# Scale rows of the down weights from the sync engine's queue, and their zero points added inside the normed layer

### What is the reference?

```python
def dequantize(imatrix, scales, zeros, group_size, out_dtype):
    rs = jnp.repeat(scales, group_size, axis=0)
    rz = jnp.repeat(zeros, group_size, axis=0)
    return ((imatrix.astype(rs.dtype) - rz.astype(rs.dtype)) * rs).astype(out_dtype)
...
x = x + _L0_xattn_ref(ctx_4096, _layernorm(x), ctx_4096)
x = x + _L0_ffn_ref(_layernorm(x), ...)            # clusters; holds the branch
x = x + _L1_xattn_ref(_layernorm(x), ctx_4096, ...)  # the normed layer, a1
x = x + _L1_ffn_ref(...)
x = x + _L2_xattn_ref(...)                         # the rotary layer, a2
x = x + _L2_ffn_ref(...)
x = x + _L3_xattn_ref(...)
# _L3_ffn_ref: down weights are 1792 x 512, one row of scales and zeros per 128 rows
down_proj = dequantize(down_w, down_s, down_z, 128, dt)
x = x + jnp.dot(silu(x @ gate_proj) * (x @ up_proj), down_proj)
```

### Which lines change?

The scale rows are no longer issued by ScalarE. The sync engine issues them between its weight loads: those of the first three pairs before the load of `a1_wo1_0` and once the first queries are done, those of each later pair i before the load of `a1_wq(i+2)_0`. The zero additions are no longer issued together ahead of the branch: GpSimd issues the one of pair g in group g of the normed layer (0 to 5), behind its share of the softmax and ahead of its gate-and-up load, and VectorE waits for pair i's addition alone, when it scales pair i in group i+1.

```diff
--- before.py
+++ after.py
@@ -973,7 +973,6 @@
 
     def scalar(act):
         if not rotary:
-            beside.scalar(act, None)
             act.wait_ge(m.s_xT, turned(layer))
             for b in range(BATCHES):
                 act.activation(swapped[:, :, 1 - b, :], m.xT[:, :, b * C:(b + 1) * C], ACT.Copy).then_inc(s_swapped, 1)
@@ -1683,11 +1682,11 @@
         pool.dma_start(wd[:, t:t + 2, :].rearrange("p t n -> p (t n)"), minus_down[:, t * D:(t + 2) * D].to_broadcast([P, 2 * D]),
                        accum_op=ALU.add).then_inc(s_dz, 16)
 
-    def add_rest(pool):
-        minus_kept(pool)
-        pool.wait_ge(s_down, 16 * (QT - FIRST) // 2)
-        for t in range(FIRST, QT, 2):
-            add_down(pool, t)
+    def add_rest(pool, i):
+        if i == 0:
+            minus_kept(pool)
+            pool.wait_ge(s_down, 16 * (QT - FIRST) // 2)
+        add_down(pool, FIRST + 2 * i)
     ph.add_rest = add_rest
 
     def load_gate_up(pool, i):
@@ -1703,20 +1702,19 @@
     def scale_row(t):
         return m.d["f3_down_scale_rows"][t:t + 1, :].to_broadcast([P, D])
 
-    def load_scales(act, i, buffers):
+    def load_scales(sp, i, buffers):
 
         if i >= 3:
-            act.wait_ge(s_wd, 2 * (i - 2))
+            sp.wait_ge(s_wd, 2 * (i - 2))
         for j in range(2):
-            act.dma_start(buffers[j][:, :], scale_row(FIRST + 2 * i + j)).then_inc(s_scale[i % 3], 16)
+            sp.dma_start(buffers[j][:, :], scale_row(FIRST + 2 * i + j)).then_inc(s_scale[i % 3], 16)
     ph.load_scales = load_scales
 
     def scale_down(ve, i, j, buffers):
 
         t = FIRST + 2 * i + j
-        if t == FIRST:
-            ve.wait_ge(s_dz, 16 * (QT - FIRST) // 2)
         if j == 0:
+            ve.wait_ge(s_dz, 16 * (i + 1))
             ve.wait_ge(s_scale[i % 3], 32 * (i // 3 + 1))
         ve.tensor_tensor(wd[:, t, :], wd[:, t, :], buffers[j][:, :], ALU.mult).then_inc(s_wd, 1)
     ph.scale_down = scale_down
@@ -1893,21 +1891,24 @@
             quantised.load_zeros(pool)
             latent.kv_loaded(pool, GROUPS - 1)
             quantised.load_down(pool)
-            quantised.add_rest(pool)
         beside_first.gpsimd = first_gpsimd
         beside_first.scalar, beside_first.vector_last = quantised.keep_minus, quantised.minus_kept
 
         def latent_gpsimd(pool, g):
+            if g < QT // 2 - 1:
+                quantised.add_rest(pool, g)
             if g < QT // 2:
                 pool.wait_ge(m.group_sems["kv"], g + 1)
                 quantised.load_gate_up(pool, g)
         beside_latent.beside = latent_gpsimd
 
-        def latent_load(act, g):
-
-            for i in range(3) if g is None else [g + 1] if 2 <= g <= QT // 2 - 3 else []:
-                quantised.load_scales(act, i, first.staging[i % 3])
-        beside_latent.scalar = latent_load
+        def scales_between(pairs):
+            def load(sp):
+
+                sp.wait_ge(m.group_sems["q"], 1)
+                for i in pairs:
+                    quantised.load_scales(sp, i, first.staging[i % 3])
+            return load
 
         def latent_scale(ve, g, j):
             if 1 <= g < QT // 2:
@@ -1964,6 +1965,9 @@
             for layer in layers:
                 layer.sync(sp)
             m.stream.between[2] = latent.load_kv
+            m.stream.between[m.stream.at["a1_wo1_0"]] = scales_between(range(3))
+            for i in range(3, QT // 2 - 1):
+                m.stream.between[m.stream.at[f"a1_wq{i + 2}_0"]] = scales_between([i])
             m.stream.load(sp)
 
             sp.wait_ge(m.s_x, 1)
```

### Where does the old version spend its time?

How to read it: one execution, slowest core, us unless ns; L and a number is a source line. 1 busy time by engine, 2 the same in 40 slices (tenths; PEclk the granted TensorE clock), 3 DMA queues, 4 the chain that set the end, 5 groups by cost and what they waited for, 6 DMA issues and landing times.

```text
span 398.0 us, 4749 instructions; the slowest of 8 cores (389.9 to 398.0 us)
## 1 busy us (share of the span) xinstructions
PE 329.3 (83%) x1535; PEld 212.8 (53%) x1535; DVE 215.8 (54%) x635; ACT 124.9 (31%) x339; POOL 97.8 (25%) x118
## 2 busy tenths in 40 slices
PE   0698798758599999997689899999998799349994
PEld 0598556345356656554345455565554566238771
DVE  6747571233865565653473244354335688465774
ACT  3454212024234323332011212122123466206552
POOL 2241215010221001110002332221124198003452
PEclk9999689869699999999999899999999899857997
DMA  7999997983358799998457889999995663000000
GB/s 191 224 295 337 330 271 142 223 218 113 53 124 244 159 260 284 287 239 226 134 142 224 216 229 259 318 272 282 295 306 164 224 177 110 0 0 2 2 2 26
DMA packets 26067, 75.64 MB, mean 190 GB/s; under 512 B 3326, under 2 KB 4122, under 8 KB 26036
## 3 DMA queue, kind: packets, MB, share of 16 engines
q1 hardware_dynamic: 17712, 56.39, 45.7%
q0 software_dynamic: 6080, 15.29, 20.6%
q10 hardware_dynamic: 2244, 3.59, 3.3%
HBM read 78.61 MB, written 0.32 MB: 198 GB/s over the span
## 4 chain that ended last, share of the span: by engine, by line
PE 67%; DVE 15%; ACT 6%; issue 5%; POOL 3%; ACTq 2%; DMA 1%; DVEq 0%
PE bank L1161 14%; PE bank L1272 14%; PE bank L1189 6%; PE bank L1261 4%; PE bank L1233 4%; PE bank L718 3%; PE bank L912 2%; ACTq L1711 2%; PE bank L1202 2%; DVE sb_f_gate L1796 2%; ACT sb_qT L1771 2%; PE bank L1247 2%; PE bank L748 1%; PE bank L706 1%; PE bank L54 1%
## 5 line engine op out<-in xcount | busy, mean ns | idle before, releaser
L1161 PE MATMUL bank<-sb_weights,sb_x_normed_turned 128*128 128x512 f32 x128 | 64.4, 635 | 0.7 <-ACT sb_x_normed_turned L318 0.7
L1272 PE MATMUL bank<-sb_weights,sb_heads 128*128 128x512 f32 x128 | 57.7, 594 | 0.8 <-DVE sb_heads L1147 0.8
L945 POOL TENSOR_TENSOR sb_probs<-sb_probs,sb_a_rtotal 128x256 f32<-128x256 f32 (+1 forms) x16 | 10.7, 670 | 143.2 <-DVE sb_a_rtotal L1138 143.2
L1272 PEld LDWEIGHTS bank<-sb_weights,sb_heads 128*128 128x128 f32 x128 | 23.1, 190 | 24.1 <-issue 22.9
L1161 PEld LDWEIGHTS bank<-sb_weights,sb_x_normed_turned 128*128 128x128 f32 x128 | 23.8, 202 | 20.8 <-issue 19.6
L1013 ACT ACTIVATE sb_qT<-bank 128x512 f32<-128x512 f32 x16 | 9.6, 597 | 71.6 <-PE bank L1202 71.6
L1147 DVE COPY sb_heads<-bank 128x512 f32<-128x512 f32 x16 | 11.1, 691 | 32.8 <-PE bank L1261 32.8
L232 POOL TENSOR_TENSOR sb_weights_low<-sb_weights,sb_weights_high 128x384 fp32r<-128x384 f32 (+2 forms) x18 | 23.3, 1317 | 15.7 <-ACT sb_weights_high L224 15.5
L1822 PEld LDWEIGHTS bank<-sb_f_x_part,sb_wide_weights 128*128 128x128 bf16 x336 | 22.3, 106 | 7.4 <-issue 3.6
L1822 PE MATMUL bank<-sb_f_x_part,sb_wide_weights 128*128 128x128 bf16 x336 | 23.4, 234 | 0.7 <-ACT sb_f_x_part L1760 0.7
L232 DVE TENSOR_TENSOR sb_weights_low<-sb_weights,sb_weights_high 128x640 fp32r<-128x640 f32 (+2 forms) x18 | 20.0, 1134 | 4.5 <-ACT sb_weights_high L224 4.0
(11 more groups left out here) (269 smaller groups left out, 633.7 us busy)
## 6 DMA issues: line engine op xcount, KB each, us to landing
sb_weights<-in_a_w SPq DMA_DIRECT2D x72, 512.0 KB, 9.6
sb_wide_weights<-in_a_w SPq DMA_DIRECT2D x8, 512.0 KB, 12.8
sb_wide_weights<-in_f_down POOLq DMA_DIRECT2D x7, 512.0 KB, 11.1
sb_wide_weights<-f_minus_down_zeros POOLq DMA_DIRECT2D x7, 512.0 KB, 12.8
sb_wide_weights<-in_f_gate_up POOLq DMA_DIRECT2D x7, 512.0 KB, 9.8
sb_wide_weights<-f_minus_gate_up_zeros POOLq DMA_DIRECT2D x7, 512.0 KB, 10.8
sb_weights<-in_f_down SPq DMA_DIRECT2D x5, 512.0 KB, 6.1
sb_weights<-in_f_gate SPq DMA_DIRECT2D x4, 512.0 KB, 5.5
```

What stands on the lines that cost most here:

```text
L1161: last = pe.matmul(q_ps[g][:, :], m.xT[:, k, :], w[:, i * D:(i + 1) * D], start=(k == 0), stop=(k == KT - 1))
L1272: last = pe.matmul(y_ps[:, :], o[:, h, :, :].rearrange("p b r -> p (b r)"), w[:, c], start=(g == 0 and h == 0), stop=(g == G - 1 and h == ...
```

### How fast was the old version?

| what | before |
|---|---|
| median time | 399.95 us (399.46 to 400.95) |
| profiled execution, its time | 399.99 us |
| its span, slowest core | 398.0 us (cores 389.9 to 398.0) |
| mean granted TensorE clock | 0.930 on that core |
| PE busy | 329.3 us (83%) |
| DVE / ACT / POOL busy | 215.8 / 124.9 / 97.8 us |
| chain that ended last, by engine | PE 67%, DVE 15%, ACT 6%, issue 5%, POOL 3%, ACTq 2% |
| chain that ended last, L1711 (scale rows issued by ScalarE) | ACTq 2% |
| software DMA queue (GpSimd's) | 15.29 MB, 20.6% of the 16 engines' span |

### What did the forecast say?

The prediction took the changed stretch as bound by TensorE's chain, with VectorE limiting the gain. From 399.95 us it took off 7 us and added 3 us for the additions: 396.0 us, range 389.5 to 403.5 us.

### Faster or slower?

The edit saved 1.3% of the run time.

The changed kernel took 396.82 us in the median beside 400.45 us for the kernel before in the same session, and the ratio is 0.9868, with a 95% interval of 0.9824 to 0.9911. Both kernels have some executions in which one die runs at a lower granted clock (here one each, of 415.19 and 421.45 us), and every ratio of this document is taken from the other executions alone, so it need not be the quotient of the medians. The change makes the kernel faster by 0.9 to 1.8%.

What follows compares the result with a forecast made beforehand.

Steps and rivals of the forecast that it cites:

- The wait for the copies: Head of the normed layer: the key product waits 5.53 us for ScalarE's copy of swapped tokens; 5.5 us counted as gain.
- about 1.5 us of lost clock: Key product's eight matmuls (3.78 us, later 1.73 us) and context product: time returning if the granted clock holds, 1.5 us counted.
- VectorE's norms: Head of the normed layer: VectorE, busy with the context's norm until 82.33 us before starting these queries, limits the gain.
- the 7 us: Head of the normed layer: forecast gain, 5.5 us for the wait and 1.5 us for the rest.
- twelve transfers ahead of the copies: Head of the normed layer: ScalarE issues twelve scale-row transfers before copying the swapped tokens, the copy starting at 83.04 us.
- The branch counted for nothing: Around the branch: six zero additions leave the crowded stretch, which may shorten the pauses; counted as nothing.
- The additions' landing: Normed layer: additions take 11 to 11.5 us against 10.6 us available; five groups grow 0.4 to 0.9 us, about 3 us.
- The lone addition: A later zero addition that took 10.6 us to land, the lower of two figures for estimating an addition's landing.
- The queue of the sync engine: Scale rows on the sync engine's queue are issued some 20 us ahead of use and should cost nothing.

### Why was the prediction right in its sum, and wrong in its terms?

**The outcome and its cause.** The prediction said 396.0 us and faster with a chance of 0.60; measured were 396.82 us, a ratio of 0.9868 (0.9824 to 0.9911). The main cause of the gain is that ScalarE no longer issues scale rows ahead of the copy of the swapped tokens: with this part alone the kernel took 395.36 us, a ratio of 0.9832 (0.9746 to 0.9919), and the other part alone, the additions moved into the layer, took 401.08 and 402.99 us beside 399.71 to 400.25 us for the kernel before. In the medians of eight cores the additions' move wins 4.6 us ahead of the first query transposes of the normed layer (about 3.7 us without a head start that this trace has from before the branch) and gives 4.6 us back inside the layer. That the forecast sum came so close is luck in part: a gain and a cost were both too small.

**The wait for the copies: right, but not what limited it.** The prediction took TensorE's wait of 5.5 us for the copies and about 1.5 us of lost clock as the gain, capped by VectorE's norms. With the scale rows moved alone the key product waits for nothing, takes 1.89 us instead of 3.78 us, and the first query transposes come 5.75 us earlier (medians of eight cores, 90.75 to 85.0 us); counted from the end of TensorE's pause at the branch, 13.9 us instead of 20.1 us. So the 7 us were about 1 us too many. The limit that the prediction named was not met here: it was to be VectorE's norms, but on six of eight cores the transposes wait for nothing, because TensorE, behind its own pause of 2.8 to 4.4 us, works through to them. VectorE became the limit only in the whole change, where TensorE's own pause is 0.7 us at most and the transposes wait 0.7 to 3.6 us for it. The prediction also spoke of twelve transfers ahead of the copies; the trace has six there, and six more in later groups, which leaves the wait and the sum as they were.

**The branch counted for nothing: a step that failed.** The prediction saw that six additions leave the stretch around the branch and gave that no value. Over the same 6 us the kernels before (core 4) and after (core 6) show this (busy time of PE, PEld, DVE, ACT and POOL, then granted clock, DMA share, GB/s):

```profile
66.00:72.00 6.00, 2.57 (x13) 1.97 (x12) 0.42 (x1) 0.76 (x2) 0.70 (x1) 1.00 1.08 214
```

```profile
66.00:72.00 6.00, 5.66 (x20) 3.38 (x19) 1.16 (x6) 1.48 (x4) 0.00 (x0) 1.00 0.10 16
```

Behind the branch every engine stands still for a while for no reason that the profile names. With the DMA engines at a share of 1.06 to 1.08, TensorE stood 2.8 to 5.2 us and VectorE 5.5 to 7.3 us; with the additions gone and the share at 0.02 to 0.38 (the eight cores), TensorE stood 0.3 to 0.7 us where a pause shows and VectorE 3.0 to 3.7 us. With only the additions moved VectorE stood 3.0 to 3.2 us, with only the scale rows moved 5.8 to 6.5 us, so the pause follows the additions. That was worth 4.6 us at the first transposes, or 3.7 us without the head start.

The traces' records of single DMA packets show what the pause waits for. The instructions come in packets of 8 KB on a queue of their own (the page's `q14 instruction`). In the changed kernel the first two of them start 0.2 to 0.35 us and 1.2 to 1.9 us after VectorE's pause begins, and VectorE goes on 1.8 to 1.9 us after the second started. In the kernel before, and in the one with the scale rows alone, where over 160 packets of GpSimd's queue (the additions) start in the first 3 us of the pause, the first instruction packet starts only after 2.7 to 3.9 us and the second after 3.8 to 5.4 us, and again VectorE goes on 1.8 to 1.9 us after the second (one core of the sixteen got a packet at 1.3 us and went on 1.8 us after its third). A packet itself takes no longer, about 0.3 us before and 0.3 to 0.6 us after. So it is the start of the instruction packets that comes late while the additions run. The Trainium skill offers a mechanism, in Runtime: NRT & Kernel Launch, section Instruction fetch mechanics: a taken branch to a page outside the window of instructions already fetched forces a DMA fetch before the engine goes on. The traces agree with it, with the fetch's packets starting 2.5 to 3.7 us later among the additions; which engine each packet served is not on record.

**The additions' landing: the right mechanism, too small, and only half of it.** The prediction said that an addition, issued behind GpSimd's share of the softmax and wanted 10.6 us later by VectorE, would be late by 0.4 to 0.9 us in each of five groups, 3 us in all. In the changed kernel VectorE waited 3.0 to 7.3 us a core, mostly in two groups (2.48 and 3.20 us on the slowest core, under 0.8 us in two others), and the stretch from the first transposes to the layer's end grew from 99.6 to 103.85 us. The term was 3 us and came to 4.25 us (the median stretch) or 4.8 us (the two marks against each other). What failed was the reading of the landing time as a property of the addition. The lone addition whose 10.6 us the prediction took as a floor was itself issued at 229.8 us in a stretch with a DMA share of 0.99. The landing time belongs to the stage as much: from 100 to 160 us the DMA engines carried this in the kernel before (core 4) and in the changed one (core 6), the last two columns being share and GB/s:

```profile
100.00:160.00 60.00, 54.32 (x211) 33.37 (x212) 37.87 (x125) 19.66 (x67) 9.82 (x12) 0.94 0.76 191
```

```profile
100.00:160.00 60.00, 54.25 (x206) 32.98 (x205) 34.40 (x111) 21.18 (x75) 12.04 (x15) 0.97 0.97 235
```

Over the eight cores the share was 0.76 to 0.89 before, 0.92 to 1.00 in the changed kernel and 0.87 to 0.94 with the scale rows moved alone. Two runs show the effect from both sides. Issuing each addition one group earlier ended VectorE's waits, but then TensorE waited 4.6 us (median core, up to 5.4 us) for streamed weights and the gain shrank to a ratio of 0.9943 (0.9901 to 0.9984). Sending the later scale rows to 16 partitions instead of 128, which leaves the other rows wrongly scaled and moves 1.4 MB less, cut the landing from about 10.4 to 8.6 us and VectorE's waits from 6.5 to 0.5 us, and the kernel took 393.51 us, a ratio of 0.9802 (0.9725 to 0.9880). With both edits neither engine waited, and the layer took 100.55 us. So what moving the additions costs is room on DMA engines that were nearly full: either the additions or the weights come late. Whether it is the bytes of the scale rows that weigh, or their form (one 2 KB row read again for every partition), was not separated.

**The queue of the sync engine: nearly free, as said.** The prediction gave the scale rows on that queue no cost. The first six issues took 3.5 to 6.1 us of a queue that had the time, and no core of the changed kernel or of the one with the scale rows alone waited for a weight or a scale row inside the layer. The bytes cost the same from either queue: the two hardware queues together moved 59.98 MB in 49.0% of the 16 engines' span before and in 49.1% with the scale rows alone (slowest cores). The Trainium skill says in Trainium Kernel Development and Optimization, section Key Constraints, that transfers from all queues run on the same 16 DMA engines, and that "issuing from several engines concurrently only saves the sequencer's issue time". The traces agree: what was saved is ScalarE's issue time, 6.8 to 9.5 us ahead of the copy.

**How the sum came out.** Forecast: 7 us won and 3 us given back. Measured in the medians of the cores: 10.35 us won at the first transposes, of which 5.55 us are left at the layer's end (so 4.8 us given back), and 4.1 us at the end of the kernel (spans of 395.55 and 391.45 us). A gain forecast 3.35 us too small and a cost forecast 1.8 us too small, with 1.45 us more lost behind the layer, came out near the forecast of 4 us. About 1 us of the 10.35 us was there before the branch, in a stretch that the change does not touch, so the gain was too small by some 2.3 us, and this too is luck. The last piece stays open: of it the linear layer that follows takes 12.8 us instead of 11.7 us in the changed kernel (median cores, from one sum into `x_own` to the next), but 11.65 us with the scale rows moved alone (12.9 us on three of its cores), and no run was spent on it.

### What carries over to other kernels?

Look at what an engine issues ahead of the one instruction that another engine waits for: six transfers issued there (6.8 to 9.5 us of issuing) held the product back by 3.6 to 5.8 us on seven of eight cores, and a queue with time to spare took them for nothing. Moving a transfer into another stage is a change of that stage's DMA load, so read its share and its landing times first; where they were nearly full here, an earlier issue only chose who waits. And a pause of all engines behind a branch is worth holding against the DMA share, and the start of the instruction packets, at that moment.

### What did the hardware show that was not expected?

- The pauses behind a runtime branch depend on DMA traffic: VectorE stood 3.0 to 3.7 us at a share of 0.02 to 0.38 and 5.5 to 7.3 us at 1.06 to 1.08. The first instruction packet started 0.2 to 0.35 us after the pause began in the first case, and 2.9 to 3.9 us after it on seven of eight cores in the second.
- Issuing a transfer is not a fixed cost. The first scale row took ScalarE 4.69 us to issue in the crowd behind the additions (core 4), one in a later group 0.33 us; six in a row took 6.8 to 9.5 us before, 5.7 to 7.5 us without the additions, and 3.5 to 6.1 us on the sync engine's queue.
- The DMA share did not tell a stage with late transfers from one without: from 100 to 160 us it stood at 0.97 in the changed kernel (core 6), where additions landed 11.3 us after their issue, and at 0.99 with fewer scale bytes (core 4), where they landed in 8.6 us. The landing time was the better reading.
